# A new order for VectorE's step in a graph layer's scatter-add, and the last flush in the next superstep

### Which function is being tuned?

```python
h = jnp.maximum(_layernorm(x, axis=-1), 0.0)
W = jnp.einsum('rb,bio->rio', comp, basis)
h_all = jnp.einsum('ni,rio->nro', h, W)
msgs = h_all[src, edge_types]
agg = jax.ops.segment_sum(msgs, dst, num_segments=6250)
rgcn_out = agg + h @ loop_w + h_bias
g = jax.nn.gelu(rgcn_out + h, approximate=False)
mu = jnp.mean(g, axis=-1, keepdims=True)
var = jnp.mean(jnp.square(g - mu), axis=-1, keepdims=True)
return x + (g - mu) * jax.lax.rsqrt(var + 1e-5) * ln_gamma + ln_beta
```

### What does the change do?

VectorE's step now runs: the next M (or, at steps 9 and 10, the coefficients and the first M of the next superstep), here, the eviction, the flush of the group before, the list of column numbers, the columns, the node tiles' work. The flush of group 10 opens the next superstep, ahead of its second M. The comparison and product of the coefficients (`relations`) are cut off and stand at step 4; the reduction stays at step 9. The column tiles are (4, 0), (4, 1), (8, 3), (8, 4), (10, 4), (10, 5) in place of (3, 4), (3, 5), (7, 4), (7, 5), (9, 5), (10, 5), and the last turn is at step 9. The table of offsets is laid out one place later, so that a superstep loads the last offset of the one before with its own.

```diff
@@ -62,7 +62,7 @@
     COL0 = 3
     BUILD = COL0 - 1
     SP_TILE = (8, GT - 1)
-    COL_TILES = ((3, GT - 2), (3, GT - 1), (7, GT - 2), (7, GT - 1), (9, GT - 1), (10, GT - 1))
+    COL_TILES = ((4, 0), (4, 1), (8, GT - 3), (8, GT - 2), (10, GT - 2), (10, GT - 1))
     OFF_POOL = (SP_TILE,) + COL_TILES
     ROW_B = 4 * D
     LOADS = 32
@@ -76,14 +76,15 @@
         (i, c) for i in (FULL_ACT, LAST_ACT) for c in range(CHUNKS)]
     DVE_STEPS = (0, 1, 2, 3, 4, 5)
     AHEAD_STEPS = (6, 7, 8, 10)
-    TURNS = ((2, (AHEAD_ACT, AHEAD_DVE)), (6, (FULL_DVE, FULL_ACT)), (8, (SHARED,)), (10, (LAST_ACT,)))
+    TURNS = ((2, (AHEAD_ACT, AHEAD_DVE)), (6, (FULL_DVE, FULL_ACT)), (8, (SHARED,)), (9, (LAST_ACT,)))
     NEV = len(TURNS)
+    RELATIONS = 4
     NCT = len(COL_TILES)
     FUSE = 3
     NDC, NAC = len(DVE_CHUNKS), len(ACT_CHUNKS)
     HALF_P = P // 2
     assert sorted(i for _, tiles in TURNS for i in tiles) == list(range(NCT))
-    assert NDC == len(DVE_STEPS) and len(AHEAD_STEPS) == CHUNKS and all(COL_TILES[i][0] < LAST_G - 1 for i in EARLY)
+    assert NDC == len(DVE_STEPS) and len(AHEAD_STEPS) == CHUNKS and all(COL_TILES[i][0] < LAST_G and COL_TILES[i][1] < LAST_T - 1 for i in EARLY)
     OFF = 16
     STAGES = 5
     GS = 9
@@ -357,18 +358,19 @@
 
         def pool_tiles(s, j):
 
+            tiles = range(tiles_in(LAST_G, j) if isinstance(s, int) and s == S_LAST else GT)
+            if isinstance(s, int) and s < COL0:
+                return tiles
             if isinstance(s, int) and s == S_LAST:
-                return tiles_in(LAST_G, j) - len([1 for i in EARLY if j == COL_TILES[i][0]]) if j < LAST_G else 0
-            if isinstance(s, int) and s < COL0:
-                return GT
-            return GT - len([1 for jr, _ in OFF_POOL if j == jr])
+                return [t for t in tiles if j < LAST_G and (j, t) not in [COL_TILES[i] for i in EARLY]]
+            return [t for t in tiles if (j, t) not in OFF_POOL]
 
         def gathered(s, j):
 
             if isinstance(s, int):
-                return 16 * sum(pool_tiles(k, j) for k in range(s + 1))
-            upto = 16 * sum(pool_tiles(k, j) for k in range(COL0 + 1))
-            return (s - COL0) * (16 * pool_tiles(COL0, j)) + upto
+                return 16 * sum(len(pool_tiles(k, j)) for k in range(s + 1))
+            upto = 16 * sum(len(pool_tiles(k, j)) for k in range(COL0 + 1))
+            return (s - COL0) * (16 * len(pool_tiles(COL0, j))) + upto
 
         def with_columns(s):
 
@@ -661,7 +663,7 @@
                         hold(pool, s_agg, (s - 1) * SG + (j + 1))
                     if j == 0 or j == GT:
                         hold(pool, s_stage, s * 2 + (1 if j == 0 else 2))
-                    for t in range(pool_tiles(s, j)):
+                    for t in pool_tiles(s, j):
                         rows = REST_E if groups < SG and j == groups - 1 and t == LAST_T - 1 and REST_E else P
                         c = j * GT + t
                         gather(h_table, rows_at(s, j)[0:rows, t, :], src_now[0:rows, c:c + 1], s_gath[j])
@@ -828,6 +830,8 @@
                     if groups < SG and j in LAST_STEPS:
 
                         q, rows = LAST_TILES[LAST_STEPS.index(j)]
+                        if q == REST:
+                            pe.wait_ge(s_ev, (S_LAST - COL0) * NEV + 1)
                         pe_node_tile_h(pe, q, last_of(q), rows)
                         if q != REST:
                             hold(pe, s_flush, s * SG + SETTLED_LAST)
@@ -1204,10 +1208,10 @@
             nc.vector.tensor_copy(step_base[:, :], iota_i[:, :]).then_inc(s_const, 1)
             comp_b = comp_sb[:, :, :].rearrange("p r b -> p b r")
 
-            def coefficients(s):
+            def relations(s):
 
                 if not (isinstance(s, int) and s == 0):
-                    dve.wait_ge(s_M, s * SG)
+                    dve.wait_ge(s_coef, s * 3)
                 nc.vector.tensor_tensor(typ_is[:, 0:ST, :],
                                         typT[:, bass.ds(s * ST, ST)].unsqueeze(2).to_broadcast([P, ST, NR]),
                                         w_rel.unsqueeze(1).to_broadcast([P, ST, NR]),
@@ -1217,6 +1221,11 @@
                                         typ_is[:, 0:ST, :].unsqueeze(2).to_broadcast([P, ST, NB, NR]),
                                         w_comp.unsqueeze(1).to_broadcast([P, ST, NB, NR]),
                                         ALU.mult).then_inc(s_coef, 1)
+
+            def coefficients(s):
+
+                if not (isinstance(s, int) and s == 0):
+                    dve.wait_ge(s_M, s * SG)
                 dve.wait_ge(s_coef, s * 3 + 2)
                 nc.vector.tensor_reduce(w_coef.rearrange("p t b -> p (t b)"),
                                         typ_comp[:, 0:ST, :, :].rearrange("p t b r -> p (t b) r"),
@@ -1264,9 +1273,12 @@
                 nc.vector.tensor_tensor(room[:, :], offs[:, :],
                                         least[:, :, :].rearrange("p s j -> p (s j)")[:, 0:NG],
                                         ALU.subtract).then_inc(s_chk, 1)
-                nc.vector.tensor_copy(offs_i[:, 0:S_LAST * OFF].rearrange("p (s j) -> p s j", j=OFF)[:, :, 0:SG],
-                                      offs[0:1, 0:S_LAST * SG].rearrange("p (s j) -> p s j", j=SG))
-                nc.vector.tensor_copy(offs_i[:, S_LAST * OFF:S_LAST * OFF + LAST_G], offs[0:1, S_LAST * SG:NG])
+                full = offs[0:1, 0:S_LAST * SG].rearrange("p (s j) -> p s j", j=SG)
+                nc.vector.tensor_copy(offs_i[:, 0:S_LAST * OFF].rearrange("p (s j) -> p s j", j=OFF)[:, :, 1:SG],
+                                      full[:, :, 0:SG - 1])
+                nc.vector.tensor_copy(offs_i[:, OFF:(S_LAST + 1) * OFF].rearrange("p (s j) -> p s j", j=OFF)[:, :, 0:1],
+                                      full[:, :, SG - 1:SG])
+                nc.vector.tensor_copy(offs_i[:, S_LAST * OFF + 1:S_LAST * OFF + 1 + LAST_G], offs[0:1, S_LAST * SG:NG])
                 dve.wait_ge(s_chk, 2)
                 flat = dloc[:, :, :].rearrange("p g t -> p (g t)")
                 nc.vector.tensor_reduce(lim[:, 0:1], flat, AX, ALU.min)
@@ -1312,6 +1324,7 @@
                              (w_ones, ones[:, 0:HALVES])):
                 nc.vector.tensor_copy(to, what).then_inc(s_ps, 1)
             dve.wait_ge(s_ps, 4)
+            relations(0)
             coefficients(0)
             make_here(0, 0)
             make_M(0, 0)
@@ -1389,40 +1402,39 @@
 
             def superstep(s, groups):
                 first = isinstance(s, int) and s == 0
+                w0 = 1 if first else 0
                 _, off = nc.values_load_multi_w_load_instructions(
-                    offs_i[0:1, bass.ds(s * OFF, groups)], engines=[mybir.EngineType.DVE],
+                    offs_i[0:1, bass.ds(s * OFF + w0, (groups + 1 if groups < SG else SG) - w0)], engines=[mybir.EngineType.DVE],
                     min_val=0, max_val=AW - WIN,
                     skip_runtime_bounds_check_because="this branch is taken where all of them are in range")
 
 
                 for j in range(groups):
-                    keep_rows(s, j)
-                    if first and 0 < j:
+                    if first and j:
                         if j + 2 < SG:
                             row_statistics(j + 2)
                         if j + 1 < SG:
                             row_scales(j + 1, bn_steps(min(j + 2, SG - 1)) + (2 if j + 2 < SG else 4))
-                        flush(s, j - 1, off[j - 1])
+                    if not first and j == 0:
+                        flush(s - 1, SG - 1, off[0])
+                        make_M(s, 1)
                     if j + 2 < groups:
                         make_M(s, j + 2)
                     elif groups == SG and j == SG - 2:
                         coefficients(s + 1)
-                    if first and j == SG - 1:
+                    elif groups == SG:
                         make_M(s + 1, 0)
-                        flush(s, j, off[j])
+                    if groups == SG and j == RELATIONS:
+                        relations(s + 1)
                     if j + 3 < groups:
                         make_here(s, j + 3)
                     elif groups == SG:
                         make_here(s + 1, j + 3 - SG)
+                    keep_rows(s, j)
+                    if j:
+                        flush(s, j - 1, off[j - w0])
                     listed = load_list(s, j)
-                    if j == 0:
-                        copy_columns(j, listed)
-                    if not first:
-                        flush(s, j, off[j])
-                        if groups == SG and j == SG - 2:
-                            make_M(s + 1, 0)
-                    if groups == SG and j == SG - 1:
-                        make_M(s + 1, 1)
+                    copy_columns(j, listed)
                     for q in range(0 if first or groups < SG else 2):
 
                         if j == SETTLED + q * APART + 1:
@@ -1432,15 +1444,15 @@
```

(11 more changed lines are left out.)

### What did one profiled run look like?

How to read it: one execution, slowest core, us unless ns; L and a number is a source line. 1 busy time by engine, 2 the same in 40 slices (tenths; PEclk the granted TensorE clock), 3 DMA queues, 4 the chain that set the end, 5 groups by cost and what they waited for, 6 DMA issues and landing times.

```text
span 1951.3 us, 54239 instructions
## 1 busy us (share of the span) xinstructions
PE 1252.1 (64%) x8021; PEld 1166.6 (60%) x8021; DVE 1295.7 (66%) x8514; ACT 1332.2 (68%) x10140; POOL 1386.4 (71%) x1485
## 2 busy tenths in 40 slices
PE   2386766667467576675675775756846857666566
PEld 1375666557467565665574665655745756556555
DVE  6973157677676676676766766766767667667673
ACT  4743248677786786777776867866877668677673
POOL 7777777677776776677767766776777767767770
PEclk9997788779788787787887877877868878778788
DMA  9735643343433443333434333434343343333440
GB/s 333 243 106 152 193 124 114 98 121 103 117 115 109 119 116 109 115 108 117 120 104 118 115 109 116 116 110 118 106 119 115 108 116 115 111 115 110 117 120 22
DMA packets 113717, 239.69 MB, mean 123 GB/s; under 512 B 30013, under 2 KB 64586, under 8 KB 113432
## 3 DMA queue, kind: packets, MB, share of 16 engines
q0 software_dynamic: 70208, 191.76, 33.9%
q1 hardware_dynamic: 41964, 39.07, 6.4%
q10 hardware_dynamic: 1260, 6.40, 0.8%
HBM read 224.31 MB, written 12.81 MB: 122 GB/s over the span
## 4 chain that ended last, share of the span: by engine, by line
ACT 44%; DVE 18%; issue 17%; PE 10%; ACTq 3%; DVEq 3%; POOL 2%; DMA 2%; SPq 1%; POOLq 0%
ACT early L1000 22%; ACT dstT L1000 11%; PE p_sum L758 8%; DVE early L1377 7%; DVE typ_comp L1216 3%; ACT L889 2%; ACT L885 2%; ACTq L992 2%; POOL gath L639 2%; DVE M L1244 2%; ACT acc L973 2%; ACT acc L977 2%; DVEq L1362 2%; DVE bn_g L1174 1%; DMA early<-h_table 1%
## 5 line engine op out<-in xcount | busy, mean ns | idle before, releaser
L639 POOL DMA_INDIRECT gath<-h_table,src_now x1397 | 1320.7, 945 | 502.9 <-issue 413.4
L758 PE MATMUL p_sum<-M,gath 128*128 128x128 f32 x6400 | 927.3, 314 | 561.5 <-DVE gath L1387 501.6
L758 PEld LDWEIGHTS p_sum<-M,gath 128*128 128x128 f32 x6400 | 905.0, 229 | 581.5 <-issue 532.5
L1000 ACT COPY early<-hT 128x2 f32 x6848 | 671.4, 190 | 184.8 <-issue 183.2
L1377 DVE TENSOR_TENSOR early<-hT,p_wide 128x2 f32<-128x2 f32 x6848 | 522.4, 153 | 40.1 <-issue 39.0
L1342 DVE TENSOR_TENSOR acc<-acc,p_sum 128x256 f32 x269 | 113.3, 421 | 460.1 <-issue 233.4
L1000 ACT COPY dstT<-hT 128x2 f32 x2688 | 262.3, 190 | 70.2 <-issue 69.1
L1244 DVE TENSOR_TENSOR M<-here,p_wide 128x768 f32<-128x768 f32 x269 | 255.5, 950 | 70.2 <-issue 56.1
L708 PE MATMUL p_out<-basis_sb,acc 128*128 128x256 f32 (+1 forms) x784 | 181.3, 385 | 0.6 <-DVE acc L1342 0.6
L973 ACT COPY acc<-acc 128x2048 f32<-128x2048 f32 x24 | 45.6, 1899 | 185.6 <-DVE acc L1342 185.6
L708 PEld LDWEIGHTS p_out<-basis_sb,acc 128*128 128x128 f32 (+1 forms) x784 | 151.7, 194 | 22.7 <-DVE acc L1342 0.8
(11 more groups left out here) (114 smaller groups left out, 649.9 us busy)
## 6 DMA issues: line engine op xcount, KB each, us to landing
gath<-h_table SPq DMA_DIRECT2D x2688, 1.0 KB
gath<-h_table,src_now POOLq DMA_INDIRECT x1397, 3.0
hT<-in_x SPq DMA_DIRECT2D x8, 768.0 KB, 10.5
h_table<-hT ACTq DMA_DIRECT2D x8, 768.0 KB, 7.3
x_nt<-in_x SPq DMA_DIRECT2D x48, 128.0 KB
h_nt<-h_table SPq DMA_DIRECT2D x48, 128.0 KB
early<-h_table SPq DMA_DIRECT2D x48, 128.0 KB, 3.3
out<-y_nt SPq DMA_DIRECT2D x48, 128.0 KB, 2.5
```

The costliest lines, as they stand in the source:

```text
L639: pool.indirect_dma_start(to, None, table, bass.IndirectOffsetOnAxis(ap=index, axis=0)).then_inc(semaphore, 16)
L758: last = nc.tensor.matmul(p_sum[j % MS][:, half * P:(half + 1) * P], rows_at(s, j)[:, t, half * P:(half + 1) * P], M[:, j % MS, t, :, :].r ...
L1000: done = nc.scalar.copy(gT[i][:, :, e:e + 1], hT[:, :, bass.ds(at[k], 1)])
```

### What were the times without the change?

| | |
|---|---|
| time, median of three runs | 1950.54 us (1950.21 to 1951.18) |
| profiled execution | 1953.01 us, span 1951.3 us |
| busy PE, DVE, ACT, POOL | 1252.1, 1295.7, 1332.2, 1386.4 us (64%, 66%, 68%, 71%) |
| GpSimd's gathers of h (L639) | 1397, mean 945 ns |
| VectorE's columns (L1377) | 6848, mean 153 ns |
| ScalarE's columns (L1000) | 6848 and 2688, mean 190 ns |
| chain that ended last | ACT 44%, DVE 18%, issue 17%, PE 10% |

### Did it help?

Change in run time: -1.3%.

The changed kernel takes 1924.3 us (median of four runs, 1923.55 to 1931.3), beside 1950.86 us for the kernel before on the same chip: ratio 0.9869, 95% interval 0.9843 to 0.9894. That is 27 us less, where 48 were forecast.

The account below looks back on a forecast made before the run. No engine was full: ScalarE's shift waiting for flush 10 tied supersteps together, with GpSimd's gathers as floor. Taking 2.2 us of GpSimd's stop per superstep, 48 us in all, gave 1902 us, 8 times in 10 between 1884 and 1932 us.

Parts of the forecast that it names:

- the move that the prediction named first: VectorE's path to flush 10: the coefficients' product (2.35 us) and its comparison leave for step 4; no separate gain given.
- GpSimd's stop: GpSimd's only stop in its gathers, 2.95 us a superstep for group 10; 2.2 us of it was counted as gain.
- The wait for TensorE would go: VectorE ahead of flush 10: TensorE finishes group 10 under step 10, so the 4.76 us wait goes.
- The superstep of 72.5 to 74.5 us: VectorE's steps added in the new order: estimated time between two flushes of group 10, second square root still holding step 8.
- GpSimd's floor: GpSimd's back-to-back gathers set the floor; only its 2.95 us stop can go, 65 us over some 22 supersteps.
- 22 supersteps: The steady part, where 2.2 us saved in each gives 48 us in all; start and tail unchanged.
- The other side: Later sums stall ScalarE's gelu and square root, late flush delays the shift: 1 us more per superstep, about 1973 us; slower 0.11.

### Why the direction was right and the gain half of what was forecast

**The main cause.** The gain comes from one part of the change: the comparison and product of the coefficients (0.70 and 2.35 us) left the stretch between the second square root and flush 10, on which ScalarE's shift and with it the next superstep wait. With that part alone in the old kernel it took 1906.3 us instead of 1948.2 (ratio 0.9776). With everything else of the change and this part undone it took 1957.2 us, a little slower than the 1949.5 us before. The rest of the change together (the order, the tiles, the earlier turn, the late flush) took some 18 us of the 42 back: the whole came to a ratio of 0.9869. It did so by one new wait, VectorE's for ScalarE's affine, and not by being worth nothing: with the second node tile's result moved out of that wait, and nothing else, the changed kernel took 1882.2 us (ratio 0.9651), 24 us less than with the products alone. Moving the result in the kernel with the products alone was not run; its trace shows no such wait.

**The time against the range.** 1924.3 us lies inside the forecast range of 1884 to 1932 us, 22 us above the 1902 us forecast. The direction is owed to the move that the prediction named first. But the prediction gave that move no share of its own; it took its 48 us from GpSimd's stop, and the affine wait, which cost the changed kernel 42 us, was not in it. That the range held does not make the sum right.

**The wait for TensorE would go.** Right: VectorE waited 4.76 us there for group 10 in the superstep shown (5.4 us on the mean) and waits no more. But on this path other work and a new wait came in for it. In the supersteps shown the stretch from the second square root to flush 10 was 15.95 us before and 15.73 after; on the mean it was 16.7 and 16.0. Out went the products of the coefficients (3.1), the columns of step 8 (2.5) and the wait (4.76), 10.4 us in all. In came the list load of step 10 (1.88), its columns (2.9), the offsets (2.85) and a wait for ScalarE's affine (1.85), 9.5 us in all, and 0.7 us of small steps. The forecast had named the columns and the offsets as coming in, but neither the list load nor the affine wait. In the old order the list load ran in the shade of the wait for TensorE, so that not all of the 4.76 us was to be had.

**The superstep of 72.5 to 74.5 us.** The forecast held that VectorE's own work stays the same, added up its steps in the new order, and got 72.5 to 74.5 us between two flushes of group 10. This is the step that failed; it measured 75.9 us (77.2 before). The sum carried the wait for the second square root but not the one behind it: with the products gone from step 9, VectorE comes to the second node tile's result 1.85 us ahead of ScalarE's affine, and everything up to flush 10 stands behind it. With the products put back to step 9 the result did not wait. With the result moved to the end of step 10 and nothing else, the superstep took 73.7 us, inside the range of the sum, and the kernel 1882.2 us.

**GpSimd's floor.** Right, but the changed kernel did not reach it. In the kernel with the result moved, GpSimd had no stop above 0.3 us from 700 to 1500 us, and its 59 gathers of 1.25 us make up the whole superstep of 73.7 us. The changed kernel is 2.2 us above it. The forecast held that GpSimd's stop of 2.95 us for group 10 was the most that could go, 65 us in all, and counted on 2.2 us of it in each superstep; this was the mis-sized term, and it came to 1.3 us. The 2.95 us was itself one of the shorter stops: fifteen of them between 600 and 1770 us in the kernel before were 2.7 to 4.2 us, 3.7 on the mean. So the 65 us was a little low; the kernel with the result moved gained 67 us.

The Trainium skill, page "Perfetto Trace Analysis", section "Identifying the Most-Contended Engine", says to take the engine with the highest occupancy as the bottleneck and to improve that first. By that, GpSimd at 72% would be the one to work on in the changed kernel. The trace agrees only for the kernel with the result moved, where GpSimd sets the superstep; 42 us were to be had first by removing a wait of VectorE, which was at 69%, with no engine's work changed.

**Where in the span.** I counted 22 supersteps and left the start and tail as they were. By the starts of the shifts in the two profiles, the twenty supersteps of the loop from the second on gave 24.8 us (1542.5 to 1517.7), the three intervals ahead of them 6.3 us, and the first shift came 2.8 us later. What follows the last shift is the same within 0.3 us. In all 28 us of span.

**The other side**, that the later sums make ScalarE wait and the delayed flush costs more than it saves, did not come true. From 700 to 1500 us ScalarE did not wait for VectorE's sums ahead of gelu, and ahead of the square roots it waited 3.2 us in all. Against the kernel with the products alone moved, the stretch behind the square root is indeed 2.3 us longer (15.97 against 13.63), and the one ahead of it only 1.5 us shorter. But it is the affine wait that makes it longer: with the result moved the stretch is 13.8 us, so the columns and offsets ahead of the flush cost about what the wait for TensorE had.

**What stays open.** With flush 10 put back into step 10, the gap in which the next superstep's offsets are loaded took 5.07 us instead of 2.85, and the kernel 1974.3 us. The trace names no releaser for it, and the cause is not known. The parts of the change other than the products were undone one at a time (the late flush 1974.3 us, the earlier turn 1939.3 us), but none was run by itself in the old kernel.

### What carries over to other kernels?

Where two engines hand a cycle back and forth, cut it at the handovers and add up each stretch by itself, with what the reordering puts into it: a wait that goes is worth only what does not take its place. When work is taken out ahead of a wait, look at the next instruction that needs another engine; here it was one multiplication and one addition, and moving them was worth 42 us. Run the parts of a compound change alone: one of them was better than the whole, and the whole was better than that part once the wait that it had brought in was removed.

### What did the runs show of the hardware that was not expected?

- VectorE's list load of 32 registers costs the same on either side of a flush: ahead of it the gap was 1.53 us and the 32 columns 2.39 us, behind it 1.37 and 2.55 us, and the step was 5.51 us both times.
- The loading of eleven offsets at the head of the loop came with a gap of 2.5 to 4.0 us in four kernels that flush with the first of them right away (the changed one, and those with the result moved, the list ahead, the products put back), and of 4.6 to 5.5 us in the one that goes on with M instead. In the kernel before, which goes on with M too, it was 3.0 to 3.3 us. The order of use alone does not explain it.
